# Class tile as the first stage entry of a running pipeline; routing marks ahead of normalising; turned rows handed on by halves

## What was changed

Four parts. (1) The class tile becomes step -1 of the pipeline of 64 tiles, so that the tiles follow it directly; it still adds nothing to the running state by its own product. (2) In unit 2 of the feed-forward GpSimd writes the marks in the place where it normalised unit 3, and VectorE normalises unit 3 instead; the spots' sums (job 10) move from before the last hidden chunk to behind the turning of unit 3. (3) Jobs 1, 6 and 10 sum into the second output bank instead of the first turning bank, and the turning no longer waits until VectorE has read them; the second half of the output waits for that instead. (4) The two halves of a unit's turned rows are signalled, copied, split and handed to TensorE one by one. In units 1 to 4 ScalarE adds the base to eight tiles in one go at the end of the unit, where it did one after each chunk.

```diff
         def order(eng, step, extra=None):
-            for s in range(1 + LAGS):
-                step(0, CLS, s, 1, None, s % 4)
-            for s in range(2 * LAGS):
-                step(1, 0, s, NPAIR, 0, s % 4)
+            for s in range(-1, 2 * LAGS):
+                step(1, s, NPAIR, 0, s % 4)
...
-                        if isinstance(s, int) and s == 0:
-                            after(pool, o_ready, no)
-                            if b is not None:
-                                pool.wait_ge(cls_kept, 2)
-                        elif not (isinstance(s, int) and s < 3):
-                            pool.wait_ge(o_ready, no - 2)
+                        after(pool, o_ready, no - 2)
+                        if isinstance(s, int) and s == 3:
+                            pool.wait_ge(cls_kept, 2)
...
-        JOBS = {(0, 4): 0, (0, 7): 1, (0, HALF_WAY): 2, (0, LATE): 3, (1, 1): 4, (1, 4): 5, (1, 7): 6, (1, HALF_WAY): 7, (1, LATE): 8, (2, 1): 9, (2, 7): 10}
+        MARKED = 3
+        JOBS = {(0, 4): 0, (0, 7): 1, (0, HALF_WAY): 2, (0, LATE): 3, (1, 1): 4, (1, 4): 5, (1, 7): 6, (1, HALF_WAY): 7, (1, LATE): 8, (2, 1): 9, (2, FC): 10}
+        SECOND = (1, 6, 10)
+        def bank_of(k):
+            return ps_y[1] if k in SECOND else ps_t0
...
                 for u in range(UNITS):
-                    if u + 1 < UNITS:
-                        normalise(u + 1, 1 - u % 2)
-                    if u == 2:
+                    if u + 1 == MARKED:
                         for e in range(2):
                             route_marks(nc, pool, g, f, e)
+                    elif u + 1 < UNITS:
+                        normalise(u + 1, 1 - u % 2)
...
                 def low_xt(u):
-                    dve.wait_ge(xt_high, u + 1)
                     for k, src in enumerate((ps_t0, ps_t1)):
-                        t = nc.vector.tensor_tensor(xn_t[:, LO, k, :], src[:, :], high(xn_t[:, HI, k, :]), ALU.subtract)
-                    t.then_inc(xt_split, 1)
+                        dve.wait_ge(xt_high, u * KC + k + 1)
+                        nc.vector.tensor_tensor(xn_t[:, LO, k, :], src[:, :], high(xn_t[:, HI, k, :]), ALU.subtract).then_inc(xt_split, 1)
...
                             if c == 0:
                                 scale(u + 1)
                                 base_factors(u + 1)
+                                if u + 1 == MARKED:
+                                    normalise(u + 1, 1 - m)
                     if exists(u + 1):
                         low_xt(u + 1)
+                        route((u, FC))
                         weigh(u + 1, 1 - m)
...
                 def high_xt(u):
-                    act.wait_ge(xt_ready, u + 1)
                     after(act, hid_ready, u * FC)
                     for k, src in enumerate((ps_t0, ps_t1)):
-                        t = nc.scalar.activation(xn_t[:, HI, k, :], src[:, :], ACT.Copy)
-                    t.then_inc(xt_high, 1)
+                        act.wait_ge(xt_ready, u * KC + k + 1)
+                        nc.scalar.activation(xn_t[:, HI, k, :], src[:, :], ACT.Copy).then_inc(xt_high, 1)
...
-                        elif u <= TPB // FC:
-                            add_base(nc, act, g, f, (u - 1) * FC + c)
                     high_hid(u, FC - 1)
                     if exists(u + 1):
                         high_xt(u + 1)
                         base(u + 1, 1 - m)
+                    if 1 <= u <= TPB // FC:
+                        for c in range(FC):
+                            add_base(nc, act, g, f, (u - 1) * FC + c)
...
                 def turn(u):
                     pe.wait_ge(xn_ready, u + 1)
-                    after(pe, xt_split, u)
-                    after(pe, f["sums_read"], jobs_until(u - 1))
+                    after(pe, xt_split, u * KC)
+                    after(pe, f["sums_read"], sums_until(u - 1, False))
                     for k, dst in enumerate((ps_t0, ps_t1)):
                         for i in range(UNIT):
                             t = nc.tensor.transpose(dst[:, i * P:(i + 1) * P], xn[:, i, k * P:(k + 1) * P], ident)
-                    t.then_inc(xt_ready, 1)
+                        t.then_inc(xt_ready, 1)
...
                     if exists(u + 1):
                         turn(u + 1)
+                    route((u, FC))
                     for c in range(HC):
                         after(pe, res_ready, (u - 1) * HC + c + 1)
+                        if c == 1:
+                            after(pe, f["sums_read"], sums_until(u, True))
```

More of the change, by code:

```diff
@@ L995, in order @@
         def order(eng, step, extra=None):
-            for s in range(1 + LAGS):
-                step(0, CLS, s, 1, None, s % 4)
-            for s in range(2 * LAGS):
-                step(1, 0, s, NPAIR, 0, s % 4)
+            for s in range(-1, 2 * LAGS):
+                step(1, s, NPAIR, 0, s % 4)
             with eng.Fori(2 * LAGS // 4, TPB // 4) as r:
                 for i in range(4):
-                    step(1, 0, r * 4 + i, NPAIR, 0, i)
+                    step(1, r * 4 + i, NPAIR, 0, i)
             for s in range(TPB, NPAIR + LAGS):
-                step(1, 0, s, NPAIR, 1 if s < NPAIR else B, s % 4)
+                step(1, s, NPAIR, 1 if s < NPAIR else B, s % 4)
                 if extra:
@@ L1012, in cls_state, with is_cls, tile_of @@
         def cls_state(s, b):
-            return b is not None and isinstance(s, int) and s < NPAIR and s % TPB == 2
+            return isinstance(s, int) and 0 <= s < NPAIR and s % TPB == 2
         def live(s, lag, n):
-            return not isinstance(s, int) or 0 <= s - lag < n
-        def two_before(no, t):
-            return no if isinstance(t, int) and t == 0 else no - 1
+            return not isinstance(s, int) or -1 <= s - lag < n
+        def is_cls(t):
+            return isinstance(t, int) and t < 0
+        def tile_of(t):
+            return CLS if is_cls(t) else t
         with nc.Block() as block:
@@ L1061, in wide, with step @@
                     return column.unsqueeze(2).to_broadcast([P, 2, KF // 2])
[L1063 removed]
+                def step(n0, s, n, b, q):
                     if live(s, 0, n):
[L1065 removed]
+                        no, t = n0 + s, tile_of(s)
                         tile = trig[:, bass.ds(t, 1), :, :].rearrange("p a c f -> p (a c) f")
[L1067 to L1075 removed]
+                        pos = post[:, bass.ds(TPB if is_cls(s) else s - b * TPB, 1), :, :].rearrange("p a c f -> p (a c f)")
+                        after(pool, o_ready, no - 2)
+                        if isinstance(s, int) and s == 3:
+                            pool.wait_ge(cls_kept, 2)
                         fk = kq[:, q, 0, 0:KF].rearrange("p (c f) -> p c f", c=2)
@@ L1101, in _ @@
             def _(pe):
-                job = route_tensor(nc, pe, g, f, g["bank"][7])
+                job = route_tensor(nc, pe, g, f, lambda k: g["bank"][7])
                 def route(s):
@@ L1114, in route, with step @@
                         job["spots"]()
-                def step(n0, t0, s, n, b, q):
+                def step(n0, s, n, b, q):
                     m = q % 2
@@ L1131, in step @@
                         no, t = n0 + s - 2, s - 2
-                        v = V[:, bass.ds((t0 + t) * DIM, DIM)]
+                        v = V[:, bass.ds(tile_of(t) * DIM, DIM)]
                         pe.wait_ge(masked_ready, no + 1)
-                        after(pe, y_ready, two_before(no, t))
+                        after(pe, y_ready, no - 1)
                         nc.tensor.matmul(ps_o[m][:, 0:DIM], masked[:, m, :], v, start=True, stop=False)
-                        if b is not None:
+                        if not is_cls(t):
                             pe.wait_ge(state_copied, states(t, b))
-                        nc.tensor.matmul(ps_o[m][:, 0:DIM], kq_t[:, m, 1, :], st[:, m if b is not None else 1, :],
+                        nc.tensor.matmul(ps_o[m][:, 0:DIM], kq_t[:, m, 1, :], st[:, m, :],
                                          start=False, stop=True).then_inc(o_ready, 1)
-                        if b is not None:
+                        if not is_cls(t):
                             nc.tensor.matmul(ps_state[0:LT, 0:DIM], kq[:, (q - 2) % 4, 0, 0:LT], v, start=False, stop=False,
@@ L1176, in step @@
                         act.wait_ge(kqt_ready, no + 1)
-                        after(act, o_ready, two_before(no, s))
+                        after(act, o_ready, no - 1)
                         nc.scalar.activation(kq_t[:, m, :, :], ps_kq[:, 0:2 * P].rearrange("p (c n) -> p c n", c=2), ACT.Copy).then_inc(kqt_copied, 1)
@@ L1181, in step @@
                         act.wait_ge(o_ready, no + 1)
-                        after(act, yt_ready, two_before(no, t))
-                        after(act, raw_done, two_before(no, t))
+                        after(act, yt_ready, no - 1)
+                        after(act, raw_done, no - 1)
```

(58 more changed lines are left out.)

26 lines of the change are left out of this document (13 added, 13 removed).

## The computation

```python
h = _L0_tok_ref(x, ...)                                   # windowed attention, (2, 4096, 256)
h = concatenate([cls_tok, h], axis=1)                     # 4097 rows per image
h = h + _L0_attn_ref(_layernorm(h), ...)
h = h + _L0_ffn_ref(_layernorm(h), ...)

# _L0_attn_ref (core): running memory of key (x) gated value, read with the query
bound_all = key_phasor[..., None] * Vg[:, :, None, :]
ret_all = cumsum(bound_all, axis=1) * conj(query_phasor)[..., None]
...
total = total + sigmoid(ltm_weight) * (persistent / pnorm)
return (layernorm(total) * out_ln_g + out_ln_b) @ out_w + out_b

# _L0_ffn_ref
weights = x @ wr + br
k = int(0.5 * s); sel_idx = top_k(weights, k)[:, :k - 1]
sel = take(x, sel_idx)
y = (gelu(sel @ w1 + b1) @ w2 + b2) * weights[sel_idx]
return zeros_like(x).at[sel_idx].set(y) + x
```

## The kernel as it stood

| what | us |
|---|---|
| time, median of three runs | 1084.26 |
| the profiled execution, time | 1081.95 |
| the profiled execution, span | 1080.2 |
| PE busy over the span | 994.9 (92%) |
| DVE busy | 743.3 (69%) |
| ACT busy | 624.2 (58%) |
| POOL busy | 534.1 (49%) |
| PE busy in 634 to 642 / granted clock | 5.63 of 8.00 / 0.50 |
| PE busy in 642 to 650 / granted clock | 7.97 of 8.00 / 0.52 |
| PE busy in 650 to 660 / granted clock | 9.75 of 10.00 / 1.00 |
| PE busy in 850 to 870 / granted clock | 16.67 of 20.00 / 0.72 |
| PE busy in 910 to 930 / granted clock | 13.46 of 20.00 / 0.90 |
| PE busy in 930 to 940 / granted clock | 9.32 of 10.00 / 0.68 |
| PE busy in 1010 to 1050 / granted clock | 40.00 of 40.00 / 1.00 |

### One profiled run, no edit

One profiled execution on the slowest core, in us unless ns is written; L12 is line 12 of the kernel. 1 busy time (PEld: TensorE's weight loads), 2 busy tenths in 40 slices (PEclk: granted clock), 3 DMA queues, 4 the chain that ended last, 5 costly groups with the idle time before them and its releaser, 6 DMA issues. The chain is left out here.

```text
span 1080.2 us, 29595 instructions
## 1 busy us (share of the span) xinstructions
PE 994.9 (92%) x10661; PEld 870.3 (81%) x10661; DVE 743.3 (69%) x2085; ACT 624.2 (58%) x1571; POOL 534.1 (49%) x870
## 2 busy tenths in 40 slices
PE   6899999999869999999999859999998599799996
PEld 5678888888659999999999738888887488688885
DVE  6999999999736866666666635666887787644442
ACT  5667777777644455555554535555655466566651
POOL 4678888888762222222222123433565345655531
PEclk9999999999989999999999859999999799899998
DMA  7111101110000000000000000113312222122100
GB/s 213 32 32 32 29 29 29 29 33 13 3 2 2 2 0 0 0 0 0 0 0 1 1 12 21 58 39 118 118 40 79 78 80 79 59 84 83 45 25 19
DMA packets 44227, 41.01 MB, mean 38 GB/s; under 512 B 4948, under 2 KB 41464, under 8 KB 44152
## 3 DMA queue, kind: packets, MB, share of 16 engines
q1 hardware_dynamic: 41080, 31.63, 9.1%
q0 software_dynamic: 3072, 8.39, 2.5%
HBM read 19.04 MB, written 20.98 MB: 37 GB/s over the span
## 5 line engine op out<-in xcount | busy, mean ns | idle before, releaser
L751 ACT ACTIVATE hid<-bank,enc_b 128x256 f32<-128x256 f32 (+1 forms) x231 | 109.3, 473 | 58.6 <-PE bank L90 58.6
L88 PE MATMUL bank<-xn_t,enc_w 128*128 128x256 f32 (+1 forms) x462 | 132.8, 287 | 1.5 <-DVE xn_t L634 1.5
L90 PE MATMUL bank<-xn_t,enc_w 128*128 128x256 f32 (+1 forms) x462 | 129.1, 279 | 0.0
L89 PE MATMUL bank<-xn_t,enc_w 128*128 128x256 f32 (+1 forms) x462 | 129.0, 279 | 0.0
L421 POOL TENSOR_TENSOR V<-V 128x512 f32<-128x512 f32 x64 | 82.8, 1293 | 56.1 <-DVE V L342 51.5
L712 POOL TENSOR_TENSOR e_agg<-e_agg,eps 128x2 f32<-128x2 f32 (+1 forms) x33 | 9.1, 275 | 198.2 <-DVE e_agg L619 198.2
L88 PEld LDWEIGHTS bank<-xn_t,enc_w 128*128 128x128 f32 x462 | 87.4, 189 | 7.4 <-issue 5.5
L464 ACT ACTIVATE V<-bank 64x128 f32<-64x128 f32 x256 | 69.5, 272 | 39.8 <-PE bank L301 34.0
L90 PEld LDWEIGHTS bank<-xn_t,enc_w 128*128 128x128 f32 x462 | 87.6, 190 | 0.0
L89 PEld LDWEIGHTS bank<-xn_t,enc_w 128*128 128x128 f32 x462 | 87.4, 189 | 0.0
L1078 POOL TENSOR_TENSOR kq<-trig,gg 128x40 f32<-128x40 f32 (+1 forms) x65 | 18.5, 284 | 120.6 <-PE bank L1138 105.5
(11 more groups left out here) (324 smaller groups left out, 3335.4 us busy)
## 6 DMA issues: line engine op xcount, KB each, us to landing
V<-in_x_t SPq DMA_DIRECT2D x64, 128.0 KB, 2.2
rows<-h SPq DMA_DIRECT2D x16, 512.0 KB, 2.8
out<-h SPq DMA_DIRECT2D x16, 512.0 KB
ffn_raw<-in_ffn_w SPq DMA_DIRECT2D x2, 1024.0 KB, 7.7
th<-in_enc_w SPq DMA_DIRECT2D x1, 896.0 KB, 6.3
V<-in_qkv_w SPq DMA_DIRECT2D x3, 256.0 KB, 3.9
r_h<-rows,idx POOLq DMA_INDIRECT x32, 2.9
out<-f_res,idx POOLq DMA_INDIRECT x32, 2.4
```

Source lines behind the costliest of these rows:

```text
L88: nc.tensor.matmul(out, lhs[HI], rhs[HI], start=start, stop=False)
L89: nc.tensor.matmul(out, lhs[HI], rhs[LO], start=False, stop=False)
L90: return nc.tensor.matmul(out, lhs[LO], rhs[HI], start=False, stop=stop)
L751: nc.scalar.activation(hid[:, c, 0:n], ring[c % RING][:, 0:n], ACT.Gelu, bias=b1[:, c:c + 1]).then_inc(gelu_done, 1)
```

## Expected

TensorE, busy 92% of the span, was taken as the bound, so only idle stretches and low clock count. Terms 4 + 6 + 1.5 + 1.5 + 1.5 = 14.5 us off 1084.3 give about 1070 us, between 1065 and 1078.

## Measured

The edit saved 1.7% of the run time.

The changed kernel takes 1065.86 us (median of four runs, 1064.57 to 1067.09), beside 1084.58 us for the kernel before on the same chip: a ratio of 0.9825, 95% interval 0.9808 to 0.9842, so about 19 us or 1.75% less. The predicted time was 1070.0 us with a range from 1065 to 1078.

What follows compares the result with a forecast made beforehand.

Steps and rivals of the forecast that it cites:

- The class tile: Retrieval's start: first ordinary tile follows 8.6 us late; less a 3.7 us step and 1 us table load, 4 us gained.
- one more step of the pipeline at 1.2 GHz: Retrieval's start: the class tile adds a step to a stretch at the low clock, costing 3.7 us.
- a table load of ScalarE: Retrieval's start: a table load now falls into the filling pipeline, costing about 1 us.
- The marks: Feed-forward, before the spots: TensorE's 7.2 us wait goes but for about 1 us, 6 us; low clock returns 1.5 us more.
- 1.5 us of low clock: After the marks' wait: TensorE ran at 0.68 in ten microseconds from 930; without the wait about 1.5 us come back.
- The banks and the halves: Turning's 3.4 us waits for the sums' reader, counted half: 1.5 us; first chunk's 2.5 us split wait: 1.5 us.
- The base adds: Not a term of the forecast; it said of the halves that later units wait for nothing there.
- The way to a slower kernel that was feared: Fuller VectorE and sums waits delay hidden chunks, clock falls in new gaps, filling eats class tile's shift: about 1087 us; slower 0.03.

## Looking back

### Why the prediction was right, and which of its terms were off

The forecast was 1070.0 us, 14.5 us less than before, and the kernel took 1065.9 us, about 19 us less (ratio 0.9825, interval 0.9808 to 0.9842). The direction and the places were right: the time went where TensorE, which is busy for over 90% of the span, had stood still or had run at the low clock. The total fell inside the stated range of 1065 to 1078 us, 0.9 us above its lower end, and there by some luck: two terms were too small, by 3.4 and 1.8 us, and the rest came to about 1 us less than forecast. In the profiled executions, from the class tile's first turn to the end, the gain is 18.6 us. Four causes give 19.4 us, the largest first, and 0.8 us are lost again (0.2 ahead of the first turning of rows, 0.6 at the turning of unit 4).

- **The class tile, 7.4 us, forecast 4.** Before, the class tile went through the pipeline alone, and the first ordinary tile started 8.6 us behind it. The forecast took these 8.6 us and charged against them one more step of the pipeline at 1.2 GHz (3.7 us) and a table load of ScalarE (1 us). These two charges failed. The first ordinary tile now starts 1.3 us behind the class tile, and from its first turn to the last retrieval product it takes 202.8 us in both kernels (842.22 less 639.43, and 836.03 less 633.27), so nothing of the 7.4 us had to be paid back. The stretch of the retrieval fell from 211.4 to 204.0 us, and with this part of the change alone to 203.9 us. The table load of 1.28 us is in the changed kernel's trace, at 641.43, but TensorE is busy in all of 642 to 644 behind it. The step was charged at the low clock, as if that were given. But the clock rises 6 us behind the class tile's first turn now, and rose 19 us behind it before, and with it up a step takes 2.8 us. The low clock hung on the lone pass: in it TensorE ran a little, waited for another engine, and ran again, and the granted clock stayed at 0.50 into the ordinary tiles, to 649. With twelve turns that nobody reads put into the gaps of the lone pass, and nothing else changed, the clock rose 6 us behind the first turn too, and the stretch took 207.8 us, 3.6 us less (the timed runs put the gain between 0.4 and 4.2 us). So about half of the 7.4 us is the clock, and the other half the order. The page "TensorE: Matmul & The Clock Gate" of the Trainium skill, section "HAM oscillation — how this bites in real kernels", describes a related pattern for waits on DMA: short bursts with waits between them send the array back to the half rate. Here the waits were shorter, 1.2 us at most, and the clock was not sent back but stayed low from the start; that filling them gave 3.6 us agrees with the page only in that gaps cost clock.
- **The marks, 6.8 us, forecast 7.5.** The marks are the table that GpSimd writes for the ranking, and from which TensorE sums the spots. The forecast said that GpSimd's 9.9 us of normalising ahead of the marks made TensorE wait 7.2 us, that about 1 us of wait would stay, and that 1.5 us of low clock would come back. The order was read rightly: from unit 1's to unit 2's first output product it takes 29.0 us instead of 35.8. The wait that stayed is 2.4 us, not 1, and has another owner, VectorE, which writes the other factor and took on the normalising (2.2 us). So the wait gave 4.8 us instead of 6; the other 2 us or so are work that ran at a clock of 0.68 behind the wait before, and at 1.00 now. With GpSimd normalising first again, and all else changed, that stretch takes 32.7 us: 3.7 us go with the normalising. The other 3.1 us are left for the rest of the change, such as the work that now stands ahead of the spots; that was not run alone. Behind the stretch 0.6 us are given back, as the turning of unit 4 waits 0.6 us for GpSimd. VectorE was the better engine by more than counting operations tells: the same four operations took GpSimd 9.9 us here, 6.0 and 5.3 us for units 1 and 2, and VectorE 2.2 us. The Trainium skill's "GPSIMD Engine Reference", section "Engine selection", sends elementwise work to VectorE, but calls operations with one input roughly line-rate on GpSimd; the numbers here differ from that, and decide.
- **The banks and the halves, 3.4 us, forecast 3.** Before, the turning of two units' rows waited 3.4 us until VectorE had read sums from the same PSUM bank, and the first hidden chunk waited 2.5 us for both halves of its rows to be split. The forecast was 1.5 us for the first (half of the waits, as VectorE's splits would come behind) and 1.5 us for the second. From the first turning to unit 1's first output product it takes 3.4 us less (3.6 less 0.2). That the sum came so near was luck, as neither part was of its size. The halves bring the first chunk 1.9 us nearer to the turning, but the work gained there runs at 1.2 GHz: with the halves undone unit 0's first output product comes only 0.7 us later. With the two jobs back in the first bank 2.4 us are lost behind the first chunk: the turning waits 2.8 us again, and the waits for splits (1.1 us) go, but the clock fell behind the wait and took their place.
- **The base adds, 1.8 us in units 3 and 4, forecast nothing.** The forecast left them out, with the argument that the later units wait for nothing. It looked for waits at the turned rows, and missed that ScalarE was full: an activation, a copy and a base add for each chunk, one every 1.58 us, where without the add it is one every 1.41 us and ScalarE waits for TensorE. With the adds at the end of the unit, the units are 24.06 instead of 24.96 us long. With only the adds put back they are 24.96 us again, and the whole takes 3.4 us more, 0.7 us of it a fall of the clock.

The way to a slower kernel that was feared (VectorE too full in unit 2, new gaps, a falling clock) took place in small: TensorE waits 2.4 us for VectorE there, and in the changed kernel the clock held.

What stays open: why the retrieval starts between 630.8 and 635.9 us in executions of the same instructions ahead of it, and what decides whether the clock falls behind a wait of some 2 us.

### What to carry to other kernels

A lone pass through a pipeline, for a special tile or a warm-up, costs twice when TensorE is the engine that bounds: the next work starts late, and the gaps in the pass can keep the clock low for that work too (filling them gave 3.6 us here). So put the special tile in as an ordinary step; here that step cost nothing that the trace shows. A wait is worth what stands behind its last owner, so ask who is next: here the marks' 7.2 us became 2.4 us of another engine. And look not only at TensorE's waits but at the period of the engine that feeds it: one every 1.58 us against 1.41 us was a loss of 0.9 us in each unit that showed as a wait of only 0.4 us.

### What the runs showed of the hardware

- A wait of TensorE of about 2 us can be followed by the low clock or not, as single executions of each kernel show. Behind the same 2.4 us wait ahead of the spots, the output product took 3.1 us at a granted clock of 1.00 in two kernels (the changed one, and the one with two jobs back in the first bank) and 4.6 us with 0.50 and 0.52 in the windows in two others (base adds between the chunks, and turned rows waited for as a whole). Behind the 1.9 us wait ahead of unit 1's turning it held in the kernel before (1.00) and fell in the three others that have the wait (the class tile's part alone, the filled pass, two jobs back in the first bank: 0.50 in a window of 2 us). It is a difference of 1.4 to 1.5 us, and the kernel before and the one with the filled pass have the same instructions there. The Trainium skill says on "TensorE: Matmul & The Clock Gate", in "What's actually happening", that the window in which activity is watched runs free and isn't tied to the kernel, so that the place of the rise differs from run to run. That would let the same wait be followed by a fall or not, and these executions fit it; no run here tests it.
- A start with gaps can keep the clock at 1.2 GHz for long: in the kernel before TensorE was busy in 5.63 of the 8 us from 634 and in 7.97 of the 8 from 642, and the granted clock was 0.50 and 0.52 in them. It rose 19 us behind the first turn, and with the gaps filled 6 us behind it. Why it stayed low through the second stretch, in which TensorE hardly stood still, isn't shown.
- The same four normalising operations took GpSimd 4.9 to 5.4 us in the changed kernel's other units and 9.9 us in unit 3 of the kernel before, at a time when VectorE wrote large tables. That the two engines slow each other there was not tested.
